# Attention and expert layer on eight cores: the residual added by VectorE, the band and the identity built on chip

**Profile.** How to read it: one execution, slowest core, us unless ns; L and a number is a source line. 1 busy time by engine, 2 the same in 40 slices (tenths; PEclk the granted TensorE clock), 3 DMA queues, 4 the chain that set the end, 5 groups by cost and what they waited for, 6 DMA issues and landing times.

```text
span 55.5 us, 994 instructions; the slowest of 8 cores (53.3 to 55.5 us)
## 1 busy us (share of the span) xinstructions
PE 49.2 (89%) x307; PEld 40.3 (73%) x307; DVE 35.3 (64%) x101; ACT 33.3 (60%) x77; POOL 29.4 (53%) x52
## 2 busy tenths in 40 slices
PE   4985999999999999999899889999999999999300
PEld 2313857788776999888799679999747888999100
DVE  0002438049879945998495379995969999943720
ACT  1905073005999479990935836885987577972830
POOL 6400000199999999869969992261319891700000
PEclk9999999999999999999999999999999999999999
DMA  0399899998300000000000000000000000000023
GB/s 0 78 303 157 176 295 322 311 308 278 128 6 0 0 0 0 0 12 0 0 0 0 0 6 0 0 6 0 0 0 12 6 0 0 0 0 0 0 80 109
DMA packets 1733, 3.60 MB, mean 65 GB/s; under 512 B 192, under 2 KB 1216, under 8 KB 1600
## 3 DMA queue, kind: packets, MB, share of 16 engines
q1 hardware_dynamic: 1584, 3.47, 21.3%
q10 hardware_dynamic: 144, 0.07, 0.6%
HBM read 3.28 MB, written 0.26 MB: 64 GB/s over the span
## 4 chain that ended last, share of the span: by engine, by line
PE 60%; DVE 10%; ACT 10%; DMA 7%; POOL 4%; issue 4%; DVEq 0%; POOLq 0%; ACTq 0%
DMA wt_sb<-wt 7%; PE ps L413 5%; PE ps L467 5%; ACT h L664 4%; PE ps L468 4%; PE ps L470 4%; PE ps L431 4%; PE ps L381 4%; PE ps L544 3%; PE ps L566 3%; PE ps L554 3%; PE ps L545 2%; POOL hs L329 2%; PE ps L426 2%; DVE scored L869 2%
## 5 line engine op out<-in xcount | busy, mean ns | idle before, releaser
L467 PE MATMUL ps<-x1T_hi,up_hi 128*128 128x256 f32 (+1 forms) x30 | 9.3, 312 | 0.0
L470 PE MATMUL ps<-x1T_lo,up_hi 128*128 128x256 f32 (+1 forms) x30 | 8.9, 296 | 0.0
L468 PE MATMUL ps<-x1T_hi,up_lo 128*128 128x256 f32 (+1 forms) x30 | 8.8, 294 | 0.0
L664 ACT ACTIVATE h<-scored,nmax 128x1024 f32<-128x1024 f32 x4 | 4.6, 1156 | 5.5 <-DVE nmax L869 5.5
L699 ACT ACTIVATE sg<-ps 128x256 f32<-128x256 f32 (+1 forms) x14 | 5.6, 409 | 2.5 <-PE ps L470 2.4
L302 POOL TENSOR_TENSOR up_lo<-up_raw,up_hi 128x256 fp32r<-128x256 f32 (+1 forms) x9 | 6.3, 705 | 0.7
L869 DVE CUSTOM_DVE_ANT_0 scored<-ps,bias 128x1024 f32<-128x1024 f32 x4 | 4.8, 1221 | 2.7 <-PE ps L405 2.4
L467 PEld LDWEIGHTS ps<-x1T_hi,up_hi 128*128 128x128 f32 x30 | 5.7, 189 | 0.4 <-issue 0.2
L287 POOL CAST x_hi<-xn_sb 128x512 fp32r<-128x512 f32 x2 | 1.2, 612 | 8.8 <-DMA xn_sb<-xn 8.8
L470 PEld LDWEIGHTS ps<-x1T_lo,up_hi 128*128 128x128 f32 x30 | 5.6, 188 | 0.2
L468 PEld LDWEIGHTS ps<-x1T_hi,up_lo 128*128 128x128 f32 x30 | 5.7, 189 | 0.0
(11 more groups left out here) (138 smaller groups left out, 127.7 us busy)
## 6 DMA issues: line engine op xcount, KB each, us to landing
up_raw<-up SPq DMA_DIRECT2D x1, 1088.0 KB, 10.6
xn_sb<-xn SPq DMA_DIRECT2D x1, 576.0 KB, 7.7
dn_raw<-dn SPq DMA_DIRECT2D x1, 576.0 KB, 11.5
xT_sb<-xt SPq DMA_DIRECT2D x2, 128.0 KB, 3.5
xT_sb<-xt SPq DMA_DIRECT2D x1, 256.0 KB, 4.0
out<-res SPq DMA_DIRECT2D x2, 128.0 KB, 1.7
const_sb<-const SPq DMA_DIRECT2D x1, 160.0 KB, 5.8
sel_raw<-sel SPq DMA_DIRECT2D x1, 128.0 KB, 11.4
```

The lines of the kernel that those rows point to most:

```text
L467: pe.matmul(dst, up_hi[:, u, :], x1T_hi[:, a:e], start=True, stop=False)
L468: pe.matmul(dst, up_lo[:, u, :], x1T_hi[:, a:e], start=False, stop=False)
L470: return pe.matmul(dst, up_hi[:, u, :], x1T_lo[:, a:e], start=False, stop=True)
L664: act.activation(h[:, NB * k:NB * (k + 1), :].rearrange("p n t -> p (n t)"), scored[:, k % 2, :], ACT.Exp, bias=nmax[:, k:k + 1], scale=-1 ...
```

**Starting point.**

| what | value |
|---|---|
| time, median of 3 runs | 57.4 us (56.76 to 58.55) |
| the profiled execution: its time; span of its slowest core (core 6) | 57.3 us; 55.5 us |
| spans of cores 0 to 7 | 54.8, 53.5, 55.2, 53.6, 55.1, 53.3, 55.5, 54.4 us |
| mean granted TensorE clock, cores 0 to 7 | 1.000, 0.991, 0.969, 1.000, 0.966, 0.986, 1.000, 1.000 |
| busy on core 6: TensorE, VectorE, ScalarE, GpSimd | 89%, 64%, 60%, 53% of the span |
| issue to landing: band (96 KB), const (160 KB), xn (576 KB) | 3.8, 5.8, 7.7 us |
| ident_2 on GpSimd (doubling the identity) | 0.40 us |
| first biased maximum on VectorE: cores 0, 5, 6, 7 | starts at 8.56, 9.40, 11.88, 10.77 us |

**Task.**

```python
# x: 4 x 1024 x 128; W: 128 x 128; 16 experts of inner width 64, two chosen per token
f = x @ W + b
e = einsum('bsd,btd->bst', f, f) + clip(|t - s|, 0, 10) * 0.01
x = layernorm(x + softmax(e) @ f)

r = sigmoid(x @ gate_w + gate_b)
values, indices = top_k(r, 2); values = values / sum(values)
shared = (silu(x @ shared_wg) * (x @ shared_wu)) @ shared_wd
experts = sum over the two of value * ((silu(x @ wg[i]) * (x @ wu[i])) @ wd[i])
out = layernorm(x + shared + experts)
```

**Patch.** The four residual products go. GpSimd adds the two parts of the normalised rows into `x1T`, and VectorE, not ScalarE, copies the down banks out, adding twice `x1T`. The band and the identity are built from an iota of GpSimd by four instructions of VectorE; the transfer of the band goes, `const` is 64 KB smaller and comes after `xn`. There are eight constant products and not seven ahead of W's square, and one more behind it. In GpSimd's queue, `root(0)` stands one split of up weights earlier, `root(1)` two; the last split of down weights stands behind `gated(6)`, followed by the new sum.

```diff
-    N_WARM = 7
+    N_WARM = 8
...
-            sp.dma_start(bias[:, T_BAND:T_BAND + N_BAND], band_d).then_inc(band_in, 16)
+            sp.dma_start(xn[:], xn_d).then_inc(xn_in, 16)
             sp.dma_start(const[:], const_d).then_inc(const_in, 16)
-            sp.dma_start(xn[:], xn_d).then_inc(xn_in, 16)
...
             pool.memset(minus_half[:], -0.5).then_inc(half_ok, 1)
+            pool.iota(steps[:], [[1, BW]], base=-MAX_DISTANCE, channel_multiplier=-1,
+                      allow_small_or_imprecise_dtypes=True).then_inc(steps_ok, 1)
...
-                pool.tensor_tensor(ident_2[:], ident, ident, ALU.add).then_inc(const_ok, 1)
...
+            def whole_x1T():
+                pool.wait_ge(x1T_lo_ok, 2)
+                pool.tensor_tensor(x1T[:], x1T_hi[:].bitcast(F32), x1T_lo[:].bitcast(F32), ALU.add).then_inc(x1T_ok, 1)
...
             split_up(4)
+            root(0)
             split_up(5)
-            root(0)
             split_up(6)
+            root(1)
             split_up(7)
             split_up(8)
-            root(1)
             pool.wait_ge(dn_in, 16)
             split_dn(0)
             split_dn(1)
+            gated(6)
             split_dn(2)
-            gated(6)
+            whole_x1T()
             gated(8)
...
-                    pe.matmul(bank(D_BANK[half], 0, HALF), dn_hi[:, QN, :], hs[:, c], start=False, stop=False)
...
-            def residual():
-                pe.wait_ge(const_ok, 3)
                 wait_piece_read(pe, 2 * N_SPLIT)
                 for half in range(2):
                     c = slice(half * HALF, (half + 1) * HALF)
-                    pe.matmul(bank(D_BANK[half], 0, HALF), ident_2[:], x1T_hi[:, c], start=True, stop=False)
-                    pe.matmul(bank(D_BANK[half], 0, HALF), ident_2[:], x1T_lo[:, c], start=False, stop=False)
+                    pe.matmul(bank(D_BANK[half], 0, HALF), dn_hi[:, QN, :], hs[:, c], start=True, stop=False)
...
             fill(N_WARM, WARM_BANK)
             square_w()
+            fill(1, WARM_BANK)
             project(0)
...
-                act.activation(yT[:, cols], bank(D_BANK[half], 0, HALF), ACT.Copy).then_inc(yT_ok, 1)
...
+            def identity_and_band():
+                dve.wait_ge(steps_ok, 1)
+                dve.tensor_scalar(ident[:], steps[:, MAX_DISTANCE:MAX_DISTANCE + P], 0.0, None, ALU.is_equal).then_inc(ident_ok, 1)
+                dve.scalar_tensor_tensor(far[:], steps[:], -1.0, steps[:], ALU.mult, ALU.max).then_inc(far_ok, 1)
+                dve.wait_ge(far_ok, 1)
+                dve.tensor_scalar(far[:], far[:], float(MAX_DISTANCE), None, ALU.min).then_inc(far_ok, 1)
+                dve.wait_ge(far_ok, 2)
+                dve.tensor_scalar(bias[:, T_BAND:T_BAND + BW], far[:], SCALE, -MAX_DISTANCE * SCALE, ALU.mult,
+                                  ALU.add).then_inc(band_ok, 1)
...
+            def keep_y(half):
+                cols = slice(half * HALF, (half + 1) * HALF)
+                dve.wait_ge(x1T_ok, 1)
+                dve.wait_ge(d_ps, half + 1)
+                dve.scalar_tensor_tensor(yT[:, cols], x1T[:, cols], 2.0, bank(D_BANK[half], 0, HALF), ALU.mult,
+                                         ALU.add).then_inc(yT_ok, 1)
...
+            identity_and_band()
             keep_a()
...
             weigh(7)
+            keep_y(0)
+            keep_y(1)
```

More of the change, by code:

```diff
@@ L43, in dram @@
         return nc.dram_tensor(name, shape, F32, kind=kind).ap()
-    C_BROW, C_GW, C_GB = P, 2 * P, 2 * P + E
-    N_CONST = 2 * P + 64
-    N_BAND = 192
+    C_BROW, C_GW, C_GB = 0, P, P + E
+    N_CONST = P + 64
     T_BAND = (QT - 1) * P
@@ L52, in build @@
     const_d = dram("const", [P, N_CONST])
-    band_d = dram("band", [P, N_BAND])
     xn_d = dram("xn", [P, KT + 1, P])
@@ L77, in build @@
         W = xn[:, KT, :]
-        ident, b_row = const[:, 0:P], const[:, C_BROW:C_GW]
+        b_row = const[:, C_BROW:C_GW]
         gate_w, gate_b = const[:, C_GW:C_GB], const[:, C_GB:C_GB + E]
-        ident_2 = sb("ident_2", [P, P], F32R)
+        steps, ident, far = sb("steps", [P, BW]), sb("ident", [P, P]), sb("far", [P, BW])
         gw = sb("gw", [P, 2 * E], F32R)
@@ L130, in build @@
         hs = sb("hs", [P, OWN], F32R)
-        yT = sb("yT", [P, OWN])
+        x1T, yT = sb("x1T", [P, OWN]), sb("yT", [P, OWN])
         y_sq, dn_sum = sb("y_sq", [P, 2, P]), sb("dn_sum", [P, P])
@@ L194, in dve_lo @@
             return sum(p in DVE_LO for p in range(q + 1))
[L196 to L202, removed]
+        wt_in, x_in, x_in1, x_in2, const_in, xn_in, up_in, dn_in, sel_in, out_done = (sem(n) for n in (
+            "wt_in", "x_in", "x_in1", "x_in2", "const_in", "xn_in", "up_in", "dn_in", "sel_in", "out_done"))
+        (pool_step, const_ok, up_ok, dn_hi_ok, dn_lo_ok, half_ok, steps_ok, rstd_ok, h_lo_ok, fill_ok, zero_ok, x_lo_ok,
+         xb_ok, su_pool_ok, x1T_ok) = (sem(n) for n in (
+            "pool_step", "const_ok", "up_ok", "dn_hi_ok", "dn_lo_ok", "half_ok", "steps_ok", "rstd_ok", "h_lo_ok", "fill_ok",
+            "zero_ok", "x_lo_ok", "xb_ok", "su_pool_ok", "x1T_ok"))
         (a_ps, q_ps, e_ps, pT_ps, oT_ps, on_ps, x1T_ps, z_ps, gate_ps, up_ps, sh_ps, gT_ps, w_ps, dn_ps, d_ps, y_ps) = (
@@ L211, in build @@
             "h_hi_ok", "sg_sh_ok", "hs_hi_ok", "sel_ok", "yT_ok", "res_act_ok", "u_ok", "dn_mean_ok", "dn_c_ok", "square_ok", "std2_ok"))
-        (a_ok, xT_lo_ok, q_lo_ok, max_ok, pT_lo_ok, rz_ok, oT_ok, y_ok, stats_ok, aggr_ok, eps_ok, x1_dve_ok, shift_ok, x1T_lo_ok, zb_ok,
+        (ident_ok, far_ok, band_ok, a_ok, xT_lo_ok, q_lo_ok, max_ok, pT_lo_ok, rz_ok, oT_ok, y_ok, stats_ok, aggr_ok, eps_ok, x1_dve_ok, shift_ok, x1T_lo_ok, zb_ok,
          z_ok, z_sq_ok, tiny_ok, safe_ok, z_rcp_ok, sig_1_ok, sig_ok, top_all_ok, top_ok, rest_ok, sum_ok, top_rcp_ok,
@@ L216, in build @@
          rstd2_ok, res_ok) = (sem(n) for n in (
-            "a_ok", "xT_lo_ok", "q_lo_ok", "max_ok", "pT_lo_ok", "rz_ok", "oT_ok", "y_ok", "stats_ok", "aggr_ok", "eps_ok", "x1_dve_ok",
+            "ident_ok", "far_ok", "band_ok", "a_ok", "xT_lo_ok", "q_lo_ok", "max_ok", "pT_lo_ok", "rz_ok", "oT_ok", "y_ok", "stats_ok", "aggr_ok", "eps_ok", "x1_dve_ok",
             "shift_ok", "x1T_lo_ok", "zb_ok", "z_ok", "z_sq_ok", "tiny_ok", "safe_ok", "z_rcp_ok", "sig_1_ok", "sig_ok",
@@ L269, in _ @@
             pool.memset(minus_half[:], -0.5).then_inc(half_ok, 1)
+            pool.iota(steps[:], [[1, BW]], base=-MAX_DISTANCE, channel_multiplier=-1,
+                      allow_small_or_imprecise_dtypes=True).then_inc(steps_ok, 1)
             pool.memset(bias[:, 0:T_BAND], 0.0).then_inc(zero_ok, 1)
-            pool.memset(bias[:, T_BAND + N_BAND:], 0.0).then_inc(zero_ok, 1)
+            pool.memset(bias[:, T_BAND + BW:], 0.0).then_inc(zero_ok, 1)
             pool.memset(sig[:, :, E:], -1.0).then_inc(fill_ok, 1)
@@ L280, in constants_ready @@
                 pool.tensor_tensor(gw[:, E:2 * E], gate_w, gw[:, 0:E].bitcast(F32), ALU.subtract).then_inc(const_ok, 1)
-                pool.tensor_tensor(ident_2[:], ident, ident, ALU.add).then_inc(const_ok, 1)
-                pool.tensor_scalar(centre[:], ident, -1.0 / P, None, ALU.add).then_inc(const_ok, 1)
+                pool.wait_ge(ident_ok, 1)
+                pool.tensor_scalar(centre[:], ident[:], -1.0 / P, None, ALU.add).then_inc(const_ok, 1)
             def split_x(h):
@@ L409, in transpose_p @@
                 if k == 0:
-                    pe.wait_ge(const_in, 16)
+                    pe.wait_ge(ident_ok, 1)
                 pe.wait_ge(max_ok, k + 1)
                 for j in range(TB):
-                    last = pe.transpose(bank(T_BANK[k] + part, j * P, (j + 1) * P), h[:, NB * k + part, j * P:(j + 1) * P], ident)
+                    last = pe.transpose(bank(T_BANK[k] + part, j * P, (j + 1) * P), h[:, NB * k + part, j * P:(j + 1) * P], ident[:])
                 last.then_inc(pT_ps, 1)
@@ L450, in transpose_x1 @@
                 for j in range(HT):
-                    last = pe.transpose(bank(X1_BANK[half], j * P, (j + 1) * P), x1[:, half * HT + j, :], ident)
+                    last = pe.transpose(bank(X1_BANK[half], j * P, (j + 1) * P), x1[:, half * HT + j, :], ident[:])
                 last.then_inc(x1T_ps, 1)
@@ L506, in transpose_gates @@
                     last = pe.transpose(bank(GT_BANK, t * P, (t + 1) * P),
-                                        g_hl[:, t, :, :].rearrange("p g c -> p (g c)").bitcast(F32), ident)
+                                        g_hl[:, t, :, :].rearrange("p g c -> p (g c)").bitcast(F32), ident[:])
                 last.then_inc(gT_ps, 1)
@@ L525, in shared_down @@
                 pe.wait_ge(dn_lo_ok, 1)
-                for half in range(2):
-                    c = slice(half * HALF, (half + 1) * HALF)
-                    pe.matmul(bank(D_BANK[half], 0, HALF), dn_hi[:, QN, :], hs[:, c], start=False, stop=False)
-                    pe.matmul(bank(D_BANK[half], 0, HALF), dn_lo[:, QN, :], hs[:, c], start=False, stop=False)
```

(32 more changed lines are left out.)

**Outcome.** Change in run time: +3.4%.

The changed kernel takes 58.92 us (58.77 to 59.12, 4 runs; a further one took 59.21 us) where the kernel before takes 57.09 us, measured beside it (56.76 to 58.55, 4 runs): 1.0345 of the time before, 95% interval 1.0173 to 1.0517. It is slower, though the interval leaves open whether by more than 2%, and it is outside the range that was predicted. In many executions of these kernels some cores are granted 0.81 of the full TensorE clock from about 12 us to the end and finish some 2 to 3 us late (cores 6 and 7 here, and nearly all runs of experiments 1 and 6), so that what follows compares cores at or near the full clock.

What follows compares the result with a forecast made beforehand. The slowest core, limited by TensorE's starting clock or GpSimd's queue, sets the time: its end falls from 55.5 to about 54 us, plus 1.8 us above span, about 56.0 us; range 55.0 to 57.3 us.

Steps and rivals of the forecast that it cites:

- moving the two inverse roots ahead in GpSimd's queue: GpSimd on core 0, ahead of the first root: the move takes one split, 1.16 us, out of the way.
- TensorE's clock at the start: Projection, 2.04 us on core 6 against 1.10 on core 5: added constant products bring 2.4 GHz early on more cores.
- the residual is worth little: TensorE on core 6: the four products sit in a 0.25 us wait for GpSimd; at most some tenths elsewhere.
- both limits: TensorE's starting clock and GpSimd's queue make cores slow; cores free of both end at 53.3 to 53.6 us.
- The last term: From the slowest core's span to the time: the profiled execution's time is 1.8 us above its span.
- GpSimd's limit: Core 0: GpSimd's queue runs without pause from xn at 11.11 us to the first root at 24.06 us.
- The strongest way to no gain: One core in eight starts at the lower clock or is held down later; time stays at 57.2 us.

Runs made afterwards that it cites:

- experiments 1 and 6: 1: changed kernel with GpSimd's old queue put back, 58.46, 58.09, 58.1, 58.11, 55.77 us; 6: changed kernel with only the two roots put back, median 58.18 us.

**Why the prediction was wrong.**

The prediction was 56.0 us with 0.57 for faster; the kernel became 3.45% slower (1.0173 to 1.0517).

**The step that failed: moving the two inverse roots ahead in GpSimd's queue was counted as a gain of one weight split, 1.16 us, on a core whose queue ran without a pause.** Two things were wrong in it. First, it took the pause-free queue of before as given, though the change itself ends it: with the band's transfer gone and the constants behind it, xn lands at 7.67 us and not 11.11 us on that core (the prediction had put perhaps 0.8 us), and GpSimd then stands idle for 2.49 us ahead of the first root. On core 3 it waits 1.49 us at the first and 1.67 us at the second. The move gains nothing on that core: the first root starts 9.9 us after its first transposes, and 9.9 us after them too with GpSimd's old queue put back into the changed kernel. Second, it priced what the move takes out of the way and not where the displaced work goes. The splits of the down weights slid to about 30.4 us, beside VectorE's chain from the logits to the gates. There the square of the logits, on 64 elements, takes about 1.3 us and not 0.24 us on six of the eight cores (1.15 us on the two others), and three more short instructions take 0.5 to 0.6 us and not 0.2 us. VectorE's gated products, which free TensorE's banks, stand between and behind these instructions, and on core 3 TensorE stands idle ahead of three products for 0.80, 0.45 and 0.36 us. The profile names VectorE for the third; the first two start 0.10 us after a gated product ends, and are missing before and with the old queue put back.

**The main cause, shown: the new order of GpSimd's queue.** With only this order in the kernel before, the time was 1.0296 of before (1.0193 to 1.0399). With only that order undone in the changed kernel, cores at the full clock ended at 53.2 to 53.8 us and not at 54.3 to 55.7 us, and the one run with all cores at the full clock took 55.77 us, against 56.73 to 56.94 us in the four shortest of seven runs of the kernel before. The other four of its five runs still took 58.09 to 58.46 us, with two to four cores granted about 0.85 of the full clock: a second cause, taken up below. With only one more GpSimd instruction beside that chain, whose result nothing reads, the kernel before took 1.018 of its time (1.0004 to 1.0356), and a core at the full clock needed 43.0 us from its first transposes to its end, where 41.3 to 41.7 us were needed before. So it is not a dependency of the order but two engines at work on SBUF at once. The Trainium skill says so in "SBUF — State Buffer", section "Who interferes with whom": an instruction of VectorE with two SBUF inputs contends with one of GpSimd that reads SBUF, over a port pair that the two share and that is an exclusive lock. The trace agrees: the square started 0.08 us after a split of 1.29 us and ended 0.08 us after it. The clip and the copy, with one SBUF input each, were held as well (0.53 and 0.59 us).

**Right: TensorE's clock at the start.** The prediction expected the added constant products to bring the higher clock early on more cores. In the profiled executions of the four kernels without them 12 of 32 cores needed 2.04 us or more for the projection, in the four kernels with them 2 of 32; in the changed kernel none. The lateness of the slowest starters, 2.5 us on one core, is gone in the profiled execution. In another run of the changed kernel, 58.77 us, two cores with a granted clock of 1.00 end at 56.9 and 57.0 us; there is no trace of it, and a late start is one possible reason.

**Right: the residual is worth little.** It said that the four products sat in a wait. Without them the weight load that follows waits 0.73 us for GpSimd's low part instead of 0.25 us on core 6, and 0.47 us instead of 0.26 us on core 3. No run took the products out alone.

**The sum.** The prediction took 53.3 to 53.6 us for cores free of both limits that it named (TensorE's clock at the start and GpSimd's queue), about 54 us for the slowest, and 1.8 us from the slowest core's span to the time, which adds up to 55.8 us and was put as 56.0 us. The last term held (a span of 57.2 us, a time of 58.98 us). With GpSimd's old queue the cores do end between 53.3 and 54.0 us in the run with all of them at the full clock, with a time of 55.77 us. GpSimd's limit was lifted without the moved roots, too: cores 0 and 2, which it held, needed 43.7 and 43.8 us from their first transposes to their end before, and in the changed kernel with the old queue the four cores at the full clock of the profiled execution need 41.5 or 41.6 us. As the change stands, the cores at or near the full clock need 43.2 to 43.4 us, where the three cores that neither limit held needed 41.3 to 41.7 us before: about 1.8 us, which takes back the better start. That the time rose by the same amount (58.92 − 57.09 = 1.83 us) is chance: it is set by the slowest core, which ends at 57.2 us and not 55.5 us in the profiled executions and has the lowered clock.

**The second cause: a lowered clock, whose origin is open.** The strongest way to no gain that the prediction named was a core that starts at the lower clock or is held down later. The second of these came, and the sum had no term for it. In four of the five executions listed for the changed kernel two or more cores were granted about 0.85 on average, and in the profiled one they set the time: they needed 45.1 and 45.2 us from their first transposes. With GpSimd's old queue such cores needed 44.1 us, so on them the queue's order costs about 1.0 us and the lowered clock 2.5 us (44.1 against 41.6 us). Either cause is enough to bring the time to 58 us: the new order in the kernel before took 58.27 and 58.71 us in the two runs with every core at the full clock, and the changed kernel with the old order took 58.09 to 58.46 us in the four runs with a lowered clock. The order is the main cause because it costs all eight cores of the profiled execution, those at or near the full clock about 1.8 us; what brings the lowered clock was not shown.

**What to carry to other kernels.**

Before work is moved within one engine's queue, look at where the displaced work lands and which short instructions of the other engine it will stand beside: here GpSimd's 1.3 us instructions on SBUF turned VectorE's 0.2 us ones into 1.2 us ones. A root moved ahead in the queue helps only if its input is already there; read the idle time ahead of it again once an earlier transfer has changed the queue. Idle time of GpSimd beside a VectorE chain was not free to fill, even with work that nobody waits for: one such instruction cost 1.8%. And undo a suspected cause alone before it is called the only one: with the queue put back, four of five runs stayed at 58 us for another reason.

**What had not been expected of the hardware.**

The collision works the other way round too. On core 7 of the changed kernel VectorE's split of x.T and GpSimd's first cast started together at 7.69 us; the cast took 1.16 us and not 0.61 us, and ended 0.47 us after VectorE's 0.69 us were over. A gated product of VectorE, with an operand in PSUM, was not held: the one at 33.20 us on core 3 took 0.41 us, with GpSimd's own product at 33.27 us beside it. Nor was every instruction on SBUF held: the reciprocal at 35.84 us took 0.17 us, as before, beside GpSimd's sum (35.12 to 36.40 us).

The granted clock has a third level here. Cores 6 and 7 of the changed kernel were granted 0.81 from the stretch after 14 us to the end (0.92 on core 7 between 12 and 14 us), the others of that die 1.00. The Trainium skill, in "TensorE: Matmul & The Clock Gate", section "Seeing it yourself", has this 13/16 level for a whole die; here two of a die's four cores had it, and the measurement decides. In the executions listed for the four kernels with the added constant products, 16 of 20 had a core with a mean clock under 0.86, of the others 5 of 27. Where these products alone were changed, the counts point the same way but are small: added to the kernel before, 2 of 4 executions (3 of 15 without them), and taken out of the changed kernel, 1 of 4 (4 of 5 with them). So whether the products cause this is not shown.
